# Parts of q and k written to HBM whole, and the score stacks loaded from there

**Trace summary.** The page is one execution under the profiler, slowest core; times in us unless marked ns, Lnnn a source line. Parts: engine busy times, 40 slices in busy tenths (PEclk is TensorE's granted clock), DMA queues, the critical chain, the costliest instruction groups (busy, mean ns, idle before and its releaser), DMA issues.

```text
span 1125.1 us, 16425 instructions
## 1 busy us (share of the span) xinstructions
PE 1043.8 (93%) x5610; PEld 444.5 (40%) x5610; DVE 856.1 (76%) x1184; ACT 764.3 (68%) x1469; POOL 606.8 (54%) x652
## 2 busy tenths in 40 slices
PE   5469999999999999999999999999999999999974
PEld 2223434444444444444344444444444444432232
DVE  5597777778878787777878787877878787788735
ACT  1146777778777777777677777867777776767731
POOL 2262454746475666647476574647557564732231
PEclk9689999999999999999999999999999999999987
DMA  4312043433323343332424333232334323133111
GB/s 126 119 57 71 16 135 58 122 82 89 96 63 108 73 132 79 99 101 63 108 53 131 77 115 87 84 90 68 113 77 129 81 87 94 45 109 78 31 38 38
DMA packets 95076, 96.24 MB, mean 86 GB/s; under 512 B 15250, under 2 KB 90898, under 8 KB 94994
## 3 DMA queue, kind: packets, MB, share of 16 engines
q1 hardware_dynamic: 91682, 92.31, 29.8%
q10 hardware_dynamic: 3312, 2.89, 0.9%
HBM read 27.00 MB, written 8.88 MB: 32 GB/s over the span
## 4 chain that ended last, share of the span: by engine, by line
PE 76%; DVE 12%; ACT 5%; issue 4%; POOL 1%; DMA 1%; ACTq 0%; SPq 0%; DVEq 0%; POOLq 0%
PE y_acc L1156 19%; PE scoresT L1123 17%; PE scores L1138 15%; PE shared L1107 12%; PE shared L1098 9%; DVE rowmax L845 5%; ACT probs L635 3%; DVE f_amax L910 1%; DVE f L828 1%; PE shared L1064 1%; PE shared L1091 1%; PE scores L1202 1%; ACT xqT L619 1%; DMA k_stack<-parts 1%; DVE y_recip L898 1%
## 5 line engine op out<-in xcount | busy, mean ns | idle before, releaser
L845 DVE TENSOR_REDUCE rowmax<-scores 128x2 f32<-128x1024 f32 x512 | 618.8, 1219 | 151.1 <-PE scores L1138 149.2
L635 ACT ACTIVATE probs<-scoresT 128x512 f32<-128x512 f32 x1024 | 598.8, 602 | 183.0 <-PE scoresT L1123 169.8
L1123 PE MATMUL scoresT<-q_stack,k_stack 98*128 98x512 bf16 x1024 | 387.2, 383 | 15.5 <-ACT probs L635 11.5
L1138 PE MATMUL scores<-k_stack,q_stack 96*128 96x512 bf16 x1024 | 308.6, 383 | 10.0 <-DVE rowmax L845 7.4
L1156 PE MATMUL y_acc<-probs,v_ones 128*17 128x512 f32 x2016 | 265.3, 598 | 0.2 <-ACT y_quad L661 0.2
L1123 PEld LDWEIGHTS scoresT<-q_stack,k_stack 98*128 98x128 bf16 x1024 | 98.1, 97 | 230.1 <-ACT probs L635 165.3
L1138 PEld LDWEIGHTS scores<-k_stack,q_stack 96*128 96x128 bf16 x1024 | 100.5, 99 | 108.3 <-DVE rowmax L845 12.8
L611 ACT ACTIVATE qk<-shared,bqk 128x256 f32<-128x256 f32 x120 | 57.3, 478 | 58.6 <-PE shared L1098 58.6
L477 POOL TENSOR_TENSOR parts<-qk,parts 128x1024 bf16<-128x1024 f32 x30 | 64.0, 2133 | 58.4 <-ACT parts L649 58.4
L507 POOL TENSOR_TENSOR f<-x,f 128x1024 f32<-128x1024 f32 x14 | 33.2, 2374 | 110.0 <-DVE f L828 110.0
L520 POOL TENSOR_TENSOR parts<-qk,sin_sb 128x512 f32<-128x512 f32 x30 | 38.5, 1284 | 96.8 <-ACT qk L611 96.8
(11 more groups left out here) (146 smaller groups left out, 954.3 us busy)
## 6 DMA issues: line engine op xcount, KB each, us to landing
q_stack<-parts SPq DMA_DIRECT2D x192, 128.0 KB
k_stack<-parts SPq DMA_DIRECT2D x186, 128.0 KB
xn<-in_L_attn_x_dram SPq DMA_DIRECT2D x16, 512.0 KB, 7.9
y_raw<-y_quad SPq DMA_DIRECT2D x120, 64.0 KB
yT<-recips SPq DMA_DIRECT2D x30, 256.0 KB
x<-in_L_attn_x_dram SPq DMA_DIRECT2D x15, 512.0 KB, 4.2
out_dram<-f SPq DMA_DIRECT2D x14, 512.0 KB, 5.2
q_stack<-maxparts SPq DMA_DIRECT2D x128, 4.0 KB, 1.7
```

The lines of the kernel that those rows point to most:

```text
L635: nc.scalar.activation(probs[:, h % 8, kt, :], scoresT[kt % 2][:, :], ACT.Exp, scale=SCALE).then_inc(exp_done, 1)
L845: nc.vector.tensor_reduce(rowmax[:, g % 2, col:col + 2], scores[pair][:, :, :], AX.X, ALU.max).then_inc(rowmax_done, 1)
L1123: nc.tensor.matmul(scoresT[kt % 2][:, :], k_stack[:, b % 2, h, kt * P:(kt + 1) * P], q_stack[:, b % 2, h, :], start=True, stop=True).then_ ...
L1138: last = nc.tensor.matmul(scores[pair][:, u, :], q_stack[0:ROWS, b % 2, h, qt * P:(qt + 1) * P], k_stack[0:ROWS, b % 2, h, :], start=True, ...
```

**Starting point.**

| what | before |
|---|---|
| time, median of 3 runs (lowest to highest) | 1128.02 us (1127.24 to 1129.18) |
| the profiled execution's own time | 1127.06 us |
| its span, first to last instruction | 1125.1 us, granted TensorE clock 0.977 |
| busy: TensorE, VectorE, ScalarE, GpSimd | 1043.8, 856.1, 764.3, 606.8 us |
| TensorE busy from 80 to 1090 us | 983.16 of 1010 us, granted clock 1.00 |
| TensorE busy from 20 to 80 us | 35.3 of 60 us |
| chain of waits, whole span | TensorE 76%, VectorE 12%, ScalarE 5%, DMA 1% |
| transfers | 96.24 MB, mean 86 GB/s; 90898 of 95076 packets under 2 KB |
| SyncE's longest waits, in total | 334.2 us for the rounded row maxima, 98.2 us for the reciprocals, 93.1 us for the final add |

**Computes.**

```python
q, k, v = (split_heads(layernorm(x) @ w + b) for w, b in ((wq, bq), (wk, bk), (wv, bv)))
q, k = rope(q, k)
attn = softmax(einsum('bhqd,bhkd->bhqk', q, k) * 16 ** -0.5)
y = einsum('bhqk,bhkd->bhqd', attn, v)          # heads joined: (B, T, D)
x = x + y @ wo + bo
z = layernorm(x)                                # rounded per row to +-127, rhs per column
x = x + (round(z / z_scale) @ round(rhs / rhs_scale)) * z_scale * rhs_scale
```

**Patch.** Each part of q or k, both halves, is written in one transfer of 256 KB to a new array in HBM, in the order dimension, head, token. Each of the six row groups of a stack is then loaded from there as 16 rows of 16 KB, six partitions apart, one transfer of 256 KB each, after a wait for the landing of the part. Per batch that is 6 writes and 12 loads. The writes stand in the slots where the transfers stood, and the loads one slot later. In the first batch SyncE and ScalarE issue them as shown.

```diff
--- before.py
+++ after.py
@@ -36,7 +36,8 @@
 ROPE_Q, ROPE_K = -20, -17
 TAKE_PART = ((-17, -14), (-13, -12))
 REST = ((-15, -13), (-12, -12))
-STACK = ((-14, -13), (-12, -11), (-10, -10))
+PUT_PART = ((-14, -13), (-12, -11), (-10, -10))
+STACK = ((-13, -12), (-11, -10), (-9, -9))
 ROWMAX = -7
 GATHER, RECIP, PUT, SPREAD = (14, 21), (16, 24), (18, 25), (23, 26)
 SCALE_Y = 27
@@ -69,7 +70,7 @@
 FIRST, END = LOAD_X + 16, 16 * B
 CONSTS = 5
 ROPE_LOADS, BIAS_LOADS = 16 * 6, 16 * 5
-PER_STACKS = 16 * 4 * len(GROUPS)
+PER_STACKS = 16 * 2 * len(GROUPS)
 
 def place(b, offset):
 
@@ -247,6 +248,7 @@
         rope_done = sem("rope_done")
         rounded = sem("rounded")
         rest_done = sem("rest_done")
+        part_put = [[sem(f"part_put{w}{n}") for n in range(3)] for w in range(2)]
         stack_loaded = sem("stack_loaded")
         scores_full = sem("scores_full")
         rowmax_done = sem("rowmax_done")
@@ -303,6 +305,9 @@
         next_ffn = sem("next_ffn")
         next_ffn_moved = sem("next_ffn_moved")
 
+
+        part_rows = nc.dram_tensor("part_rows", (2, 3, HD, H, T), BF16, kind="Internal").ap()
+
         block = ctx.enter_context(nc.Block())
 
         x_tok = x.rearrange("b (n p) d -> b p n d", p=P)
@@ -311,15 +316,18 @@
         @block.sync
         def _(sp):
 
-            def put_parts(b, which, part):
+            def put_part(which, part):
+
+                sp.dma_start(part_rows[which, part].rearrange("(s d) h t -> (d h) s t", s=2),
+                             parts[:, which, part, :, :]).then_inc(part_put[which][part], 16)
+
+            def load_stack(b, which, part):
 
                 stack = (q_stack, k_stack)[which]
+                sp.wait_ge(part_put[which][part], 16 * (b + 1))
                 for g, pair in enumerate(GROUPS):
-                    if pair[which] != part:
-                        continue
-                    for half in range(2):
-                        sp.dma_start(stack[2 * g + half:ROWS:ROWS // HALF, b % 2],
-                                     parts[:, which, part, half, :]).then_inc(stack_loaded, 16)
+                    if pair[which] == part:
+                        sp.dma_start(stack[g:ROWS:len(GROUPS), b % 2], part_rows[which, part]).then_inc(stack_loaded, 16)
 
             for n in range(TT):
                 sp.dma_start(xn[:, n, :], x_tok[0][:, n, :]).then_inc(first_x[n], 16)
@@ -329,13 +337,17 @@
             sp.wait_ge(first_xT, 2)
             sp.dma_start(xn[:, :, :], x_tok[1]).then_inc(x_loaded, 16)
             sp.wait_ge(first_rounded, 1)
-            put_parts(0, 0, 0)
+            put_part(0, 0)
+            load_stack(0, 0, 0)
             sp.wait_ge(first_rounded, 2)
-            put_parts(0, 0, 1)
+            put_part(0, 1)
             sp.wait_ge(first_rounded, 3)
-            put_parts(0, 1, 0)
+            put_part(1, 0)
             sp.wait_ge(first_rest_q, 2)
-            put_parts(0, 0, 2)
+            put_part(0, 2)
+            load_stack(0, 0, 1)
+            load_stack(0, 1, 0)
+            load_stack(0, 0, 2)
 
             def slot(s):
                 b = batch_after_first(s, LOAD_X)
@@ -366,15 +378,22 @@
                 for part in range(3):
                     for which in range(2):
                         b = batch_after_first(s, STACK[part][which])
+                        if b is not None:
+
+                            wait(sp, scoresT_full, 64 * (b - 1))
+                            load_stack(b, which, part)
+                for part in range(3):
+                    for which in range(2):
+                        b = batch_after_first(s, PUT_PART[part][which])
                         if b is None:
                             continue
 
                         if part < 2:
                             wait(sp, rounded, 4 * (b - 1) + 2 * part + which + 1)
-                            wait(sp, scoresT_full, 64 * (b - 1))
                         else:
                             wait(sp, rest_done, 4 * (b - 1) + 2 + which + 1)
-                        put_parts(b, which, part)
+                        wait(sp, stack_loaded, PER_STACKS * b)
+                        put_part(which, part)
                 for m in range(2):
                     b = batch_at(s, PUT[m])
                     if b is not None:
@@ -573,12 +592,14 @@
                 last.then_inc(first_rounded, 1)
 
             def put_first_k(part):
+                act.dma_start(part_rows[1, part].rearrange("(s d) h t -> (d h) s t", s=2),
+                              parts[:, 1, part, :, :]).then_inc(part_put[1][part], 16)
+
+            def load_first_k(part):
+                act.wait_ge(part_put[1][part], 16)
                 for g, (_, other) in enumerate(GROUPS):
-                    if other != part:
-                        continue
-                    for half in range(2):
-                        act.dma_start(k_stack[2 * g + half:ROWS:ROWS // HALF, 0],
-                                      parts[:, 1, part, half, :]).then_inc(stack_loaded, 16)
+                    if other == part:
+                        act.dma_start(k_stack[g:ROWS:len(GROUPS), 0], part_rows[1, part]).then_inc(stack_loaded, 16)
 
             act.wait_ge(first_rope, 1)
             take_first(0, 0)
@@ -592,6 +613,8 @@
             put_first_k(1)
             act.wait_ge(first_rest_k, 2)
             put_first_k(2)
+            load_first_k(1)
+            load_first_k(2)
             act.wait_ge(first_rest_q, 2)
 
             def unit(s, pos):
```

**Estimate beforehand.** TensorE was taken to set the pace, busy 983 of 1010 us in steady state. With the steady-state wait taken as nil, 1128.0 less 2 us at the start gave 1126 us, range 1120 to 1141.

**After the run.** The edit cost 4.6% of the run time.

| what | before | after |
|---|---|---|
| time, median (lowest to highest) | 1127.70 us (1127.24 to 1129.18, 4 runs) | 1180.29 us (1177.96 to 1182.72, 4 runs) |
| ratio, 95% interval | | 1.0464 (1.0434 to 1.0494) |
| profiled execution's own time, span | 1127.06, 1125.1 us | 1177.96, 1175.9 us |
| TensorE's busy and idle time in the steady stretch | 983.16 and 26.84 us (80 to 1090) | 1001.99 and 58.01 us (80 to 1140) |
| bytes moved | 96.24 MB | 121.41 MB |

The account below looks back on a forecast made before the run.

Parts of the forecast that it names:

- What bounds the kernel: Steady state, 80 to 1090 us: TensorE sets the pace, busy 983 of 1010 us; transfers count only at start or if late.
- SyncE comes to the last write earlier: Each steady-state batch: six issues less, 3.9 us, bring SyncE to k's last put earlier if the rests are ready; wait nil.
- the 7.3 us that were there: Steady state: last k transfers issued from 415.63, needed at 422.93; put, two loads and landings would take 7.45 us, just missing.
- The landings: Time for a 256 KB transfer to land: 2.2 us towards HBM and 3.3 us from it, at other times of this kernel.
- The way to the other side: Landings take 1 us more under load, TensorE waits about 1 us in each of 15 batches: near 1141 us; slower: 0.30.
- The start: Before the first row scores, at 45.23 us: k's last loads issued near 39.5 to 40, landing near 43, 2 us sooner.

**Why the prediction was wrong.**

The main cause of the 52.6 us: SyncE waits in program order for each part's landing in HBM. The wait for k's second part, with the loads behind it, stood in front of the writes of the third parts and made them late; their own landing came on top, and the stacks reached TensorE late in 14 of the 15 batches behind the first. With all loads of the first two parts moved one slot further behind their writes, and nothing else changed, the kernel took 1130.4 us instead of 1180.3; with only the loads of k's second part moved one slot, behind the writes of the third parts, it took 1131.9. With the waits kept, but the third parts sent straight to the stacks without a landing in HBM, it took 1138.2. More bytes and other shapes were not it: with the same number, size and shape of transfers, but loads that read what the first batch had written and so waited for no landing (the later batches' own q and k are left out), it took 1128.2.

- **What bounds the kernel: right.** The prediction had TensorE set the pace, with 983 of 1010 us busy in the steady state, and the transfers count only at the start or where stacks come late. They came late: behind the first batch TensorE waited 35.1 us for them, in 14 batches.
- **The failed step: SyncE comes to the last write earlier.** The prediction saw that a write, its landing, the loads and their landing would fill the 7.3 us that were there. It then let six issues less per batch, 3.9 us, bring the write forward, and took the wait as nil. It left out that SyncE itself stands at the landings, 159.6 us over the run, some 10 us a batch, and so comes to the write later: in the batch read, the writes of the third parts began 8.6 us after k's third part was ready (432.70 and 424.10), where the transfers that they replaced had begun 4.8 us after it (413.88 and 409.13). The 3.8 us between them are the stretch in which SyncE stood in front of the loads of k's second part and then issued them (428.86 to 432.70); with these loads behind the writes it was 4.4 us (417.68 and 413.32). The Trainium skill, DMA: Bandwidth & Descriptors, in its section Anatomy of one DMA — SWDGE (gpsimd) path, says that a semaphore wait happens on the issuing sequencer before dispatch and not in the DMA engines; the trace agrees, with the 159.6 us on SyncE's queue.
- **The landings: too short.** Taken as 2.2 us to HBM and 3.3 us from it, by transfers at other times of the kernel; measured 3.8, and 3.8 to 3.9. By these medians that put 2 us more into each batch's path. It was not enough by itself: with the loads of k's second part alone moved, the landings were 3.7 us to HBM and 3.9 to 4.1 us from it, and the kernel took 1131.9 us. The Trainium skill, DMA: Bandwidth & Descriptors, in the same section, fits 2.0 us plus the bytes over 436 GB/s for GpSimd's path, an estimate of 2.6 us for 256 KB; these transfers, which SyncE issues, took over 1 us longer, and the measurement decides.
- **The way to the other side: right in where the cost shows, wrong in why, and too small.** The prediction's strongest way to a slower kernel was that landings 1 us longer under load make TensorE wait 1 us in each of 15 batches, 1141 us. The landings were longer, but the order of SyncE's waits decided. The wait was 2.5 us a batch (35.1 over 14), and it brought a second cost that the prediction had not named: after a wait of 3.16 us TensorE's granted clock was 0.50 for the next 3 us, and below 0.75 for 3 us behind 11 of the 14 waits. The steady stretch's matmuls took 18.8 us more.
- **The start: a forecast of 2 us sooner that did not come.** The first row scores ran at 45.77 us instead of 45.23. The issue of k's last load ended at 38.25 us, 1.3 to 1.8 us earlier than the 39.5 to 40 forecast, but the load took 7.96 us to land where "3 us or a little more" was taken, with the other loads of both stacks in flight; what made the landing so long was not tried. The 1.09 us that the prediction read as the last of k's six issues are those of the fifth; the last began at 37.86 us and took 1.26. That changes little in its sum.

What stays open: the 3 us between before and the kernel with all loads moved (ratio 1.0027, 1.0017 to 1.0038). It has 6.3 us of waits for the stacks, 3.9 us of them in the first batch; which share of the 3 us is the start and which the later waits was not tried. Open too is why the kernel with the third parts sent straight to the stacks took 1138.2 us in the median: its one trace is of an execution of 1132.8 us.

**What to carry to other kernels.**

When a copy is split into a write and a load, the load's wait for the landing sits in the issuing engine's program order, and what it delays is whatever stands behind it. Put the load far enough behind its write that the landing has passed, and never ahead of a write that the critical path needs. To cost such a change, walk the issuing queue through one batch with its new waits and compare the time of the last issue with the time when its data is ready and when it is needed. The number of issues saved does not answer this: here 3.9 us of issues saved went with writes that came 3.8 us later.

**What the runs showed of the hardware.**

The waits of TensorE cost more than their length: with 31.2 us of added idle time in the steady stretch came 18.8 us of slower matmuls, and the granted clock fell to 0.50 behind a wait of 3.16 us. It did not fall behind every wait: 11 of 14 were followed by 3 us below 0.75, and behind three, of 1.41, 2.10 and 2.94 us, it stayed at 1.00. And 25 MB more through the DMA engines, with median landings of 3.8 to 4.8 us, cost nothing measurable (1.0008, 0.9998 to 1.0019) where no load had to wait for the landing of a write.
